# The taps of a short convolution, spread over four engines

## The diff under test

The outer taps leave VectorE for two kinds of projection. For v of batches 2 and 3 (SHIFTED) TensorE multiplies by three weights, each already scaled by its tap (w_tap), into one bank with the input shifted by one token, and ScalarE writes the result out with the bias; w_tap is made once, by three small products and one pass of VectorE. For the gates of order 1 (m from 8) ScalarE writes all three taps, the outer ones into side tiles, and GpSimd adds the sides. The gates of order 0 stay with VectorE, but those of batches 2 and 3 (m = 6, 7) come behind the gating of step 0 and the products of step 1. The tokens of step 2 go to banks 4 and 5, where step 1's spectra were. Weight chunks 5 and 6 are split behind step 3's second half instead of step 2's. Declarations of tiles and semaphores are left out below.

```diff
 WEIGHTS_COPIED_AT = ((0, 13), (1, 7), (1, 14))
-CHUNKS_AT = {(0, 1): (2,), (1, 0): (3,), (1, 1): (4,), (2, 1): (5, 6)}
+CHUNKS_AT = {(0, 1): (2,), (1, 0): (3,), (1, 1): (4,), (3, 1): (5, 6)}
 LATE_CHUNKS_AT = {(0, 8): 7, (0, 11): 8}
...
             return (GROUPS - 1, m) if m < B else ((m - B) // B, m % B)
+        SHIFTED = range(HB, B)
+        FIRST_LATE = 2 * B
+        def tap_sides(m):
+            if m % 2:
+                return tap_side[:, 0], tap_side[:, 1]
+            return (a[:].rearrange("p b d -> p (b d)") for a in (ga, ga_sign))
+        def token_bank(s, b):
+            return bank[(4 if s == 2 else 0) + b % 2]
...
             pool.wait_ge(proj_in, 64)
+            g = GROUPS - 1
+            gp.tensor_copy(tap_rep[:], cols[:, 3 + g:12 + g:3].unsqueeze(2).to_broadcast([P, 3, P])).then_inc(tap_rep_done, 1)
+            pool.wait_ge(tap_rep_done, 1)
             taps = cols[:, 3:12].rearrange("p (k g) -> p k g", k=3)
             link(gp.tensor_tensor(tap_bias[:], taps, cols[:, 0:3].unsqueeze(1).to_broadcast([P, 3, GROUPS]), ALU.mult))
-            link(gp.tensor_tensor(conv_bias[:, 1], tap_bias[:, 1], cols[:, 12:15], ALU.add))
-            link(gp.tensor_tensor(conv_bias[:, 0], conv_bias[:, 1], tap_bias[:, 2], ALU.add))
-            link(gp.tensor_tensor(conv_bias[:, 2], conv_bias[:, 1], tap_bias[:, 0], ALU.add))
+            link(gp.tensor_tensor(mid_bias[:], tap_bias[:, 1], cols[:, 12:15], ALU.add))
+            link(gp.tensor_tensor(conv_bias[:, 0], mid_bias[:], tap_bias[:, 2], ALU.add))
+            link(gp.tensor_tensor(conv_bias[:, 2], mid_bias[:], tap_bias[:, 0], ALU.add))
             gp.tensor_tensor(conv_bias[:, 1], conv_bias[:, 2], tap_bias[:, 2], ALU.add).then_inc(conv_bias_done, 1)
...
+            def add_sides(m):
+                pool.wait_ge(sides_done, m - FIRST_LATE + 1)
+                left, right = tap_sides(m)
+                out_m = conv_out(m)
+                link(gp.tensor_tensor(out_m[:, 1:L], out_m[:, 1:L], left[:, 0:L - 1], ALU.add))
+                gp.tensor_tensor(out_m[:, 0:L - 1], out_m[:, 0:L - 1], right[:, 0:L - 1], ALU.add).then_inc(late_gates_done, 1)
             for q in range(EARLY_CHUNKS):
...
                         split_weights(c)
+                    if (s, kt) in ((1, 1), (2, 0)):
+                        add_sides(FIRST_LATE + s - 1)
                     if (s, kt) == (STEPS - 2, NK - 1):
...
                     if (s, kt) == (STEPS - 1, 0):
+                        for m in step_projections(STEPS - 1):
+                            add_sides(m)
                         split_h2(0)
...
                 act_e.wait_ge(proj_mm, m + 1)
+                if m in SHIFTED:
+                    for i, cut in enumerate((slice(0, 1), slice(1, L - 1), slice(L - 1, L))):
+                        last = sc.activation(conv_out(m)[:, cut], conv_bank(m)[:, cut], ACT.Identity, bias=conv_bias[:, i, g:g + 1])
+                    last.then_inc(v_done, 1)
+                    return
+                if m >= FIRST_LATE:
+                    if m >= FIRST_LATE + 2:
+                        act_e.wait_ge(late_gates_done, m - FIRST_LATE - 1)
+                    left, right = tap_sides(m)
+                    sc.activation(conv_out(m), conv_bank(m)[:], ACT.Identity, bias=mid_bias[:, g:g + 1], scale=cols[:, 6 + g:7 + g])
+                    sc.activation(left[:, 0:L - 1], conv_bank(m)[:, 0:L - 1], ACT.Identity, bias=tap_bias[:, 0, g:g + 1],
+                                  scale=cols[:, 3 + g:4 + g])
+                    sc.activation(right[:, 0:L - 1], conv_bank(m)[:, 1:L], ACT.Identity, bias=tap_bias[:, 2, g:g + 1],
+                                  scale=cols[:, 9 + g:10 + g]).then_inc(sides_done, 1)
+                    return
                 for i, cut in enumerate((slice(0, 1), slice(1, L - 1), slice(L - 1, L))):
...
                 act_e.wait_ge(v_t, HB * s + b % HB + 1)
-                sc.activation(tok_hi[:, :, b], bank[b % 2][:].rearrange("p (j d) -> p j d", j=NJ),
+                sc.activation(tok_hi[:, :, b], token_bank(s, b)[:].rearrange("p (j d) -> p j d", j=NJ),
                               ACT.Copy).then_inc(tok_hi_done, 1)
...
+            for c in CHUNKS_AT[STEPS - 1, NK - 1]:
+                split_weights(c)
             scale_by_channel(0)
...
                 dst, src = conv_out(m), conv_bank(m)
-                dve.wait_ge(mid_done, m + 1)
+                dve.wait_ge(mid_done, m + 1 if m < HB else m + 1 - len(SHIFTED))
                 link(ve.scalar_tensor_tensor(dst[:, 1:L], src[:, 0:L - 1], cols[:, 3 + g:4 + g], dst[:, 1:L],
...
                 dve.wait_ge(tok_hi_done, HB * s + b % HB + 1)
-                ve.tensor_tensor(tok_lo[:, :, b], bank[b % 2][:].rearrange("p (j d) -> p j d", j=NJ),
+                ve.tensor_tensor(tok_lo[:, :, b], token_bank(s, b)[:].rearrange("p (j d) -> p j d", j=NJ),
                                  tok_hi[:, :, b].bitcast(F32), ALU.subtract).then_inc(tok_lo_done, 1)
...
                 dve.wait_ge(inv_mm, HB * s + b % HB + 1)
+                if s < 2:
+                    dve.wait_ge(gates_done, HB * s + b % HB + 1)
+                else:
+                    dve.wait_ge(late_gates_done, HB * (s - 2) + b % HB + 1)
                 ve.tensor_tensor(by_parity(v[:, b]), bank[6 + b % 2][:].rearrange("p (par m) -> p par m", par=2),
...
             fold(0, FILTER_EVEN[0])
+            dve.wait_ge(tap_rows_mm, 1)
+            g = GROUPS - 1
+            ve.tensor_tensor(w_tap[:], bank[2][:, 0:3 * D].rearrange("p (k d) -> p k d", k=3),
+                             w_in_t[:, g * D:(g + 1) * D].unsqueeze(1).to_broadcast([P, 3, D]), ALU.mult).then_inc(w_tap_done, 1)
             rotate(0)
...
                 for kt in range(NK):
+                    if (s, kt) == (1, 1):
+                        gate(0, step_batches(0)[0])
                     if s + kt:
...
                     if s and kt == NK - 1:
-                        gate(s - 1, step_batches(s - 1)[0])
+                        if s > 1:
+                            gate(s - 1, step_batches(s - 1)[0])
                         multiply_spectra(s, kt, step_batches(s - 1)[1])
...
                     add_products(s, kt)
-                    if s + kt == 0:
-                        for m in range(HB, B):
-                            outer_taps(m)
-                    if (s, kt) in ((0, 1), (1, 0)):
+                    if (s, kt) in ((0, 1), (1, 1)):
                         for m in step_projections(s):
                             outer_taps(m)
-                if 1 <= s:
-                    for m in step_projections(s + 1):
-                        outer_taps(m)
...
                 last.then_inc(h_mm, 1)
-            keep_busy(bank[2], 3)
+            keep_busy(bank[2], 1)
             pe.wait_ge(proj_in, 64)
+            pe.wait_ge(tap_rep_done, 1)
+            for k in range(3):
+                last = te.matmul(bank[2][:, k * D:(k + 1) * D], tap_rep[:, k], ident[:], start=True, stop=True)
+            last.then_inc(tap_rows_mm, 1)
...
                     pe.wait_ge(filt_done, 2)
+                if m in SHIFTED:
+                    out, from_h = conv_bank(m), h_t[:, b]
+                    pe.wait_ge(w_tap_done, 1)
+                    te.matmul(out[:], w_tap[:, 1], from_h, start=True, stop=False)
+                    te.matmul(out[:, 1:L], w_tap[:, 0], from_h[:, 0:L - 1], start=False, stop=False)
+                    te.matmul(out[:, 0:L - 1], w_tap[:, 2], from_h[:, 1:L], start=False, stop=True).then_inc(proj_mm, 1)
+                    return
                 te.matmul(conv_bank(m)[:], w_in_t[:, g * D:(g + 1) * D], h_t[:, b], start=True,
...
                         pe.wait_ge(h_lo_done, 2 - par)
+                        if kt and not par:
+                            pe.wait_ge(w_tap_done, 1)
                     for part in range(2):
...
             pe.wait_ge(ga_copied, 1)
-            keep_busy(bank[2], 1)
+            keep_busy(bank[3], 1)
             for m in range(HB):
...
                     if s == 2:
+                        pe.wait_ge(y_done, NK + 1)
+                    if s == 3:
                         pe.wait_ge(gates_done, 2 + b % HB + 1)
...
                         par, jj = divmod(j, NK)
-                        last = te.transpose(bank[b % 2][:, j * P:(j + 1) * P],
+                        last = te.transpose(token_bank(s, b)[:, j * P:(j + 1) * P],
                                             v[:, b, 2 * P * jj + par:2 * P * (jj + 1):2], ident[:])
...
                 elif s < STEPS - 1:
-                    pe.wait_ge(gates_done, 2 * (s + 1) + i + 1)
+                    pe.wait_ge(sides_done, 2 * (s - 1) + i + 1)
                 if s:
```

More of the change, by code:

```diff
@@ L144, in build @@
         w_out_t = sb("w_out_t", [P, D])
+        w_tap = sb("w_tap", [P, 3, D])
+        mid_bias = sb("mid_bias", [P, GROUPS])
         w_out_g = sb("w_out_g", [P, B, D])
@@ L169, in build @@
```

(9 more changed lines are left out.)

## What the kernel has to compute

```python
def _depthwise_conv3(x, w, b):
    xp = jnp.pad(x, ((0, 0), (0, 0), (1, 1)))
    return w[:, 0, None] * xp[:, :, :-2] + w[:, 1, None] * xp[:, :, 1:-1] + w[:, 2, None] * xp[:, :, 2:] + b[:, None]
res = u @ w_in.T + b_in                      # (B, L, 3 D)
res = _depthwise_conv3(res.transpose(0, 2, 1), conv_w, conv_b).reshape(B, ORDER + 1, D, L)
x, v = res[:, :-1], res[:, -1]
for n in range(ORDER):
    v_fft = jnp.fft.rfft(v, n=2 * L, axis=-1)
    h_fft = jnp.fft.rfft(h[n], n=2 * L, axis=-1)
    y = jnp.fft.irfft(v_fft * h_fft, n=2 * L, axis=-1)[..., :L]
    v = y * x[:, n]
...                                          # output projection, residual, second norm
for gu, dn, c in experts:                    # 32 experts, top 6, and a shared one
    acc = acc + c[:, None] * (silu(xf @ gu[:I].T) * (xf @ gu[I:].T) @ dn.T)
```

## The kernel as it stood

| what | value |
|---|---|
| time, median of 3 runs | 285.47 us (285.29 to 285.74) |
| the profiled execution: its own time | 288.57 us |
| its span | 286.8 us |
| TensorE busy (PE) | 252.4 us, 88% |
| VectorE busy (DVE) | 221.9 us, 77% |
| GpSimd busy (POOL) | 172.2 us, 60% |
| ScalarE busy (ACT) | 150.2 us, 52% |
| mean granted TensorE clock | 0.957 |

### Profiler output for the unedited kernel

One profiled execution on the slowest core, in us unless ns is written; L12 is line 12 of the kernel. 1 busy time (PEld: TensorE's weight loads), 2 busy tenths in 40 slices (PEclk: granted clock), 3 DMA queues, 4 the chain that ended last, 5 costly groups with the idle time before them and its releaser, 6 DMA issues.

```text
span 286.8 us, 4376 instructions
## 1 busy us (share of the span) xinstructions
PE 252.4 (88%) x1266; PEld 204.3 (71%) x1266; DVE 221.9 (77%) x513; ACT 150.2 (52%) x282; POOL 172.2 (60%) x149
## 2 busy tenths in 40 slices
PE   1899779959999559987898999898999999999993
PEld 0878746856979558965686688585788888888871
DVE  1998899998898898789499769999567675676750
ACT  2388664844466115062983754543664555645550
POOL 1327959994669917092664863553756666566561
PEclk9999997995999956999799999999999999999999
DMA  4895003011010200395431252472399745348501
GB/s 140 232 423 225 0 1 110 2 55 56 12 45 2 56 0 0 77 179 93 129 75 38 78 153 75 127 141 72 78 155 152 166 122 139 81 114 162 126 0 37
DMA packets 18067, 28.17 MB, mean 98 GB/s; under 512 B 3194, under 2 KB 7935, under 8 KB 17535
## 3 DMA queue, kind: packets, MB, share of 16 engines
q1 hardware_dynamic: 17470, 23.74, 34.8%
q0 software_dynamic: 576, 4.19, 3.8%
HBM read 26.62 MB, written 1.31 MB: 97 GB/s over the span
## 4 chain that ended last, share of the span: by engine, by line
POOL 23%; DVE 23%; PE 22%; issue 20%; ACT 4%; DMA 4%; SPq 2%; POOLq 1%; DVEq 0%
POOL act_lo L513 23%; PE bank L1110 5%; PE bank L1112 5%; PE bank L1111 5%; PE bank L1168 3%; DVE masked L959 2%; DMA pair_weights<-comb_rows 1%; DVE stats L778 1%; DMA x<-in_x 1%; DVE act L1077 1%; DVE act L1081 1%; DVE xhat L830 1%; PE bank L1206 1%; SPq L373 1%; DVE v L856 1%
## 5 line engine op out<-in xcount | busy, mean ns | idle before, releaser
L513 POOL TENSOR_TENSOR act_lo<-act,act_hi 128x512 fp32r<-128x512 f32 x68 | 87.7, 1293 | 62.4 <-ACT act_hi L715 62.0
L1077 DVE TENSOR_TENSOR act<-bank,pair_weights 128x512 f32<-128x512 f32 x62 | 42.7, 688 | 28.2 <-PE bank L1112 23.8
L1110 PE MATMUL bank<-tok_hi,w_lo 128*128 128x512 f32 (+1 forms) x136 | 56.6, 416 | 3.7 <-DVE act L1081 3.6
L726 ACT ACTIVATE bank<-bank 128x512 f32<-128x512 f32 x62 | 36.1, 581 | 41.9 <-PE bank L1112 41.8
L715 ACT ACTIVATE act_hi<-act 128x512 fp32r<-128x512 f32 x68 | 42.4, 625 | 27.2 <-DVE act L1081 26.8
L1111 PE MATMUL bank<-tok_lo,w_hi 128*128 128x512 f32 (+1 forms) x136 | 54.7, 402 | 0.0
L1112 PE MATMUL bank<-tok_hi,w_hi 128*128 128x512 f32 (+1 forms) x136 | 54.7, 402 | 0.0
L1081 DVE TENSOR_TENSOR act<-bank,act 128x512 f32<-128x512 f32 x62 | 42.9, 692 | 5.9 <-ACT bank L726 1.7
L1110 PEld LDWEIGHTS bank<-tok_hi,w_lo 128*128 128x128 f32 x136 | 26.2, 193 | 11.8 <-DVE act L1081 6.4
L1110 PE MATMUL bank<-act_hi,w_lo 128*128 128x512 f32 x68 | 28.3, 417 | 3.1 <-POOL act_lo L513 3.0
L1112 PEld LDWEIGHTS bank<-tok_hi,w_hi 128*128 128x128 f32 x136 | 26.3, 193 | 6.3
(11 more groups left out here) (167 smaller groups left out, 516.6 us busy)
## 6 DMA issues: line engine op xcount, KB each, us to landing
pair_weights<-comb_rows SPq DMA_DIRECT2D x128, 128.0 KB, 3.3
w_stage<-in_w_experts SPq DMA_DIRECT2D x8, 384.0 KB, 3.1
x<-in_x SPq DMA_DIRECT2D x4, 256.0 KB, 5.4
fwd_hi<-in_fwd_hi POOLq DMA_DIRECT2D x1, 1024.0 KB, 5.3
fwd_lo<-in_fwd_lo POOLq DMA_DIRECT2D x1, 1024.0 KB, 8.0
inv_hi<-in_inv_hi POOLq DMA_DIRECT2D x1, 1024.0 KB, 9.9
inv_lo<-in_inv_lo POOLq DMA_DIRECT2D x1, 1024.0 KB, 12.4
out<-x SPq DMA_DIRECT2D x4, 256.0 KB, 2.4
```

The source lines that it names most:

```text
L513: gp.tensor_tensor(act_lo[:, half_slot(u)], act[:, u % USLOTS], act_hi[:, half_slot(u)].bitcast(F32), ALU.subtract).then_inc(act_lo_done, 1)
L726: sc.activation(gate[:] if u < PAIRS else silu_shared[:], gate[:], ACT.Silu).then_inc(silu_done, 1)
L1077: ve.tensor_tensor(act[:, u % USLOTS], bank[UP_BANKS[u % USLOTS]][:], pair_weights[:, u % WSLOTS], ALU.mult).then_inc(gated_done, 1)
L1110: te.matmul(dst, sl, mh, start=start, stop=False)
```

## Timing with the edit

Run time went up by 2.7%.

The kernel after takes 293.81 us (median of 4 runs, 293.46 to 294.25), the kernel before 285.61 us (285.29 to 286.02): 1.027 times, with an interval of 1.023 to 1.032, so 8.2 us slower. The profiled execution of after took 293.46 us, with a span of 291.4; the profiled one of before took 288.57, about 3 us more than its unprofiled ones, so the two spans differ by only 4.6 us. The kernel before moved between 285.2 and 289.6 us over all its runs on three occasions, and experiments are therefore compared by their ratio to the runs of before taken with them.

The account below looks back on a forecast made before the run. From 36 to 97 us VectorE was taken as nearly always busy, with TensorE waiting for its gating. Minus 1.7 for the projections, plus 0.5 for GpSimd and 0.2 for the load, gave minus 1.0: 284.5 us, range 282.3 to 286.5.

Parts of the forecast that it names:

- VectorE loses twelve passes: From 36 to 97 us, VectorE was to lose twelve of its 24 outer-tap passes at 0.75 us each, about 9 us.
- gating of step 0 stays at about 65 us: Removed pairs offset by four more products (3.8 us) and later w_lo and spectra: gating at 65 again, within 0.5.
- The projections behind it run at full rate, minus 1.7 us: After step 0's gating, TensorE idles less before the two projections, which take 1.9 us instead of 3.6.
- GpSimd's two pairs of additions ahead of step 2's last spectra cost 0.5 us: Two pairs, additions of 1.3 us each, stand there with little slack; ScalarE waits for the first too; charged 0.5 us.
- Step 3's two pairs fit before the tokens' split: GpSimd's additions for step 3 were to fit ahead of the tokens' split, with no charge in the sum.
- Weight chunks behind step 3, 0.2 us for the load in front of the comb rows: Chunk 7's load waits for chunk 5, then stands directly ahead of the comb rows' store on the chain; charged 0.2 us.
- The way to the other side that the prediction named: GpSimd falls behind at both places beyond the charge and the load delays comb rows: 287.0 us; slower given 0.23.

## Afterwards

### Why the prediction was wrong

The main cause of the slower time is that four GpSimd additions of 1.26 us, moved onto an idle stretch of GpSimd, hold up VectorE's short instructions in the norm of batch 0. From the residual to the normalised rows (xhat) took 9.1 us instead of 5.2. Put alone into the kernel before, four such additions lengthened the same stretch by 3.9 us and made that kernel 1.011 times as long; taken out of the changed kernel they brought the stretch back to 5.2 us and the time from 1.027 to 1.010 times the kernel before (from 293.8 to 290.7 us by the medians).

Point by point:

- VectorE loses twelve passes, and gating of step 0 stays at about 65 us: right. It came at 64.8 (64.3 before), and GpSimd's split of the first weight chunks (w_lo) moved from 42.6 to 45.9, as argued. Counted from step 0's first product the gating came after 27.8 us in both kernels; counted from the first taps it came 1.0 us later, for a reason that the sum did not have (the last point of this list).
- The projections behind it run at full rate, minus 1.7 us: the mechanism held, the size was in part luck. They took 1.88 us in all six kernels with the change, instead of 3.62, and step 2's second product came 1.8 us earlier, counted from step 0's first (41.95 against 43.73). But the kernel before with only the four spare additions, which come later, took 3.12 us for these projections and reached that product after 42.60 us. Against that execution of the old steps the gain is 0.65 us.
- GpSimd's two pairs of additions ahead of step 2's last spectra cost 0.5 us: mis-sized. Counted from step 2's second product, the y_lo pair behind them ended after 13.95 instead of 10.93 us and the residual of batch 0 came 1.6 us later. About half of this is a wait that the prediction did not have: ScalarE's last taps waited for those additions in order to reuse a side tile, and the copy that VectorE folds with stood behind them; VectorE idled 4.2 us. With two more side tiles, in a kernel that also left out step 3's additions and split the chunks behind step 2, this idle time fell to 2.6 us and the residual came 0.8 us earlier. The other half reads as the additions' own time in GpSimd's order, which no run takes out. So the steps, forecast to gain 1.2 us up to the residual, lost 0.8.
- "Step 3's two pairs fit before the tokens' split": this is the step that failed. They do fit in GpSimd's order, ending at 106.1 against a split at 110.8. But it was judged by GpSimd's queue alone, and not by what the other engine does at that time. The clue was in the profile of before: of the norm's four-column instructions the first took 1.09 us and the next 0.17, and the slow one ended as a GpSimd instruction did.
- Weight chunks behind step 3, 0.2 us for the load in front of the comb rows: the store took 2.9 instead of 1.6 us, but in the trace of after off the chain, and not because of the load. In the three kernels with the chunks split behind step 2 again the load was issued 22 to 26 us ahead of the store, which took 2.8 to 3.2 us all the same; in the two with the steps of before it took 1.6 and 1.7. What makes it slower stays open. Where it was on the chain, comb to the first act took 11.7 to 11.8 us instead of 10.8. The cost of the chunks was another one of the same kind as the norm's: the split held the weight sum, four columns wide, for 1.27 us instead of 0.17. Putting the chunks back removed that and moved nearly as much of GpSimd's work under the norm, 1.2 us.
- Not in the sum at all: making the scaled weights. TensorE's second filter half waited for VectorE's product into w_tap, and from the first taps to step 0's first product every kernel with w_tap took 14.1 us and each without it 13.1. That the 1.0 us is this wait is read from the chain; no run isolates it.

The way to the other side that the prediction named, GpSimd falling behind and the load holding the comb rows, with 287.0 us, was not it: GpSimd did fall behind at step 2's last spectra, but not where the 4 us arose.

The traces account for 6.5 of the 8.2 us up to the experts' first act, and for 7.6 if the old steps are taken at the 42.60 us of their other execution. Behind it the two profiled kernels differ the other way by 1.4 us; but the same work took 160.4 to 162.1 us in the eight traces, and the profiled execution of before was itself 3 us longer than its unprofiled ones. So where the rest lies stays open.

### What to carry to other kernels

In this kernel idle time of GpSimd was not free where VectorE was at that time in a chain of short dependent instructions with SBUF operands: each of them may wait for the GpSimd instruction under way, up to its whole length, whatever its own. Before work is moved to GpSimd, list what VectorE does in the stretch where it lands, and count instructions, not microseconds. Where the chain can't be avoided, an operand in PSUM frees its steps, but the next SBUF-to-SBUF instruction then takes the wait (xhat, 3.44 us instead of 1.12). And a gain that rests on TensorE's clock in one profiled execution is best looked up in a second one of the same code.

### What the runs showed of the hardware

- A VectorE step on 128x4 elements took 0.16 to 0.17 us with GpSimd idle and 1.11 to 1.19 us beside a GpSimd addition of 1.26 us. Between two GpSimd additions one step or none got through at 0.16 before the next was held. GpSimd's own additions did not lengthen (1.25 to 1.27 us).
- With one operand in PSUM and one in SBUF the same kind of step took 0.16 to 0.17 us throughout the additions. The norm's conversion (TENSOR_SCALAR, one SBUF input) took 1.18 us beside GpSimd when it wrote to SBUF, and 0.17 when it wrote to a PSUM bank 0.1 us into an addition.
- The store of the comb rows, 64 KB, took 1.6 and 1.7 us in the two kernels with the steps of before and 2.8 to 3.2 in the six with the change, wherever the load of chunk 7 stood.
- TensorE's granted clock was lower behind the longer gaps: the four instructions of two projections took 3.62 us behind gaps of 2.5 and 1.0 us in the kernel before, and 1.88 us in the kernel after, where the gap before them was 1.3 us. The granted clock from 60 to 70 us was 0.71 in the one (part of it at 1.2 GHz) and 1.00 in the other (2.4 GHz). The kernel before with four spare additions, the same code there, had gaps of 2.3 and 1.0 us, and then 3.12 us at a granted clock of 0.83; so with nearly the same gaps the loss still differed by 0.5 us in these instructions.
